# A decoder layer on eight cores: reordered ramp into cross-attention, and ScalarE writes the mask into PSUM for every second head

### What is the reference?

```python
x = x + self_attention(layernorm(x))                    # one head
x = x + cross_attention(layernorm(x), ctx, mask)        # below
x = x + experts(layernorm(x))                           # 8 experts, top 2, gelu
# cross_attention, 16 heads of 16 dims
query, key_, value = heads(x @ wq.T), heads(ctx @ wk.T), heads(ctx @ wv.T)
query, key_ = rope(query), rope(key_)
scores = einsum('bhqd,bhkd->bhqk', query, key_) / sqrt(16)
scores = where(mask == 0, -1e9, scores)
out = (softmax(scores) @ value).joined() @ wo.T
```

### What was edited?

Ramp: `selfO` of the second batch moves from behind step 0 to behind step 1, `x2T` from 4 to 5, with their partners on ScalarE and VectorE. The second batch's keys are sent before all maxima. The first half of a batch's queries waits for the zeroing of that half alone. GpSimd splits the weight WV earlier and zeroes the second half of the queries later, and splits the last keys before a root. ScalarE rounds the second batch's first keys before it copies the values.

Loop: for odd heads from 3, ScalarE copies the transposed mask into the PSUM buffer after the exponential of two heads before, and `scoresT` accumulates onto it without the product with the identity.

```diff
-DURING = {0: [("selfO", 1)], 2: [("values", 1)], 4: [("x2T", 1)], 7: [("queries", 1)],
+DURING = {1: [("selfO", 1)], 2: [("values", 1)], 5: [("x2T", 1)], 7: [("queries", 1)],
...
-                sp.wait_ge(stacks_zeroed, 3 + 2 * b)
+                sp.wait_ge(stacks_zeroed, 2 + 2 * b + c)
...
+            for c in range(C):
+                stack_keys(1, c)
             for g in range(NGROUPS):
                 send_maxima(g)
-                if g == 0:
-                    for c in range(C):
-                        stack_keys(1, c)
...
             split_weight(WQ, 3)
-            zero_queries(0, 1)
+            split_weight(WV, 4)
             root(1, 0)
...
-            split_weight(WV, 4)
+            zero_queries(0, 1)
             mix_keys(1, 0)
             sum_keys(1, 0)
             mix_keys(1, 1)
             split_keys(1, 0)
             sum_keys(1, 1)
+            split_keys(1, 1)
             root(1, 1)
-            split_keys(1, 1)
...
                 a.activation(probs[:, i % NPROBS], scoresT_ps[i % 2][:], ACT.Exp, scale=INV_SQRT_DK).then_inc(
                     probs_ready, 1)
+                if i % 2 and i + 2 < HEADS:
+                    act.wait_ge(probs_ready, i + 1)
+                    a.copy(scoresT_ps[1][:], maskT[:]).then_inc(scoresT_seeded, 1)
...
+            round_keys(1, 0)
             copy_values(0)
-            for c in range(C):
-                round_keys(1, c)
+            round_keys(1, 1)
...
-            during = {0: [lambda: add_self_attention(1)], 1: [lambda: moments(1, 1)], 2: [lambda: normalise(1, 1)],
+            during = {1: [lambda: add_self_attention(1)], 2: [lambda: moments(1, 1)], 3: [lambda: normalise(1, 1)],
...
-                wait(pe, probs_ready, i - 1)
-                for t in range(T):
-                    t_.matmul(scoresT_ps[i % 2][:, t], kstack[0:STACK_END[b], h, t * P:(t + 1) * P],
-                              qstack[0:STACK_END[b], b, h, :],
-                              start=True, stop=False)
-                    last = t_.matmul(scoresT_ps[i % 2][:, t], ident_b[:], maskT[:, t], start=False, stop=True)
+                seeded = i % 2 and i > 2
+                if seeded:
+                    wait(pe, scoresT_seeded, (i - 1) // 2)
+                else:
+                    wait(pe, probs_ready, i - 1)
+                for t in range(T):
+
+                    last = t_.matmul(scoresT_ps[i % 2][:, t], kstack[0:STACK_END[b], h, t * P:(t + 1) * P],
+                                     qstack[0:STACK_END[b], b, h, :],
+                                     start=not seeded and (i != 1 or t == 0), stop=bool(seeded), skip_group_check=True)
+                    if not seeded:
+                        last = t_.matmul(scoresT_ps[i % 2][:, t], ident_b[:], maskT[:, t], start=False, stop=True,
+                                         skip_group_check=True)
```

More of the change, by code:

```diff
@@ L331, in decoder_layer @@
         scoresT_ready = sem("scoresT_ready")
+        scoresT_seeded = sem("scoresT_seeded")
         probs_ready = sem("probs_ready")
@@ L839, in _ @@
             centre(1, 1)
-            during = {2: [lambda: copy_values(1)], 3: [lambda: scale_rows(1, 1)], 4: [lambda: round_out("x2T", 1)],
+            during = {2: [lambda: copy_values(1)], 3: [lambda: scale_rows(1, 1)], 5: [lambda: round_out("x2T", 1)],
                       6: [lambda: round_experts(0)],
```

### Where does the old version spend its time?

One profiled execution on the slowest core, in us unless ns is written; L12 is line 12 of the kernel. 1 busy time (PEld: TensorE's weight loads), 2 busy tenths in 40 slices (PEclk: granted clock), 3 DMA queues, 4 the chain that ended last, 5 costly groups with the idle time before them and its releaser, 6 DMA issues.

```text
span 129.8 us, 2589 instructions; the slowest of 8 cores (126.9 to 129.8 us)
## 1 busy us (share of the span) xinstructions
PE 114.5 (88%) x866; PEld 92.1 (71%) x866; DVE 86.5 (67%) x369; ACT 67.4 (52%) x136; POOL 62.0 (48%) x85
## 2 busy tenths in 40 slices
PE   7997979878479699499999999998996997999991
PEld 2366868768458378377775877866776997899991
DVE  0346747998757983945668868666169789464952
ACT  3006991353546762225478676457544783439710
POOL 8656999385933798647005600018716087600000
PEclk9999999999999999855999999999999999999999
DMA  2999981004992019340512040000040000000202
GB/s 71 219 264 260 305 218 48 3 19 116 180 139 38 0 28 182 43 121 1 162 47 80 1 130 38 1 1 0 6 163 0 0 5 0 0 0 0 86 0 81
DMA packets 8012, 9.91 MB, mean 76 GB/s; under 512 B 1152, under 2 KB 6496, under 8 KB 8000
## 3 DMA queue, kind: packets, MB, share of 16 engines
q1 hardware_dynamic: 7728, 9.49, 29.4%
q10 hardware_dynamic: 272, 0.26, 0.6%
HBM read 6.02 MB, written 0.52 MB: 50 GB/s over the span
## 4 chain that ended last, share of the span: by engine, by line
PE 43%; DVE 19%; issue 16%; POOL 8%; ACT 5%; DMA 5%; SPq 1%; DVEq 0%; POOLq 0%
DVE scores_ps L1047 6%; PE pv_ps L1292 6%; PE scores_ps L1418 5%; PE scoresT_ps L1235 4%; PE work_ps L1251 4%; DVE maxima L1047 4%; PE scoresT_ps L1251 3%; PE work_ps L1226 3%; DMA kstack<-rope 3%; DMA raw_experts<-in_w 2%; PE scoresT_ps L1418 2%; PE work_ps L1418 2%; PE scores_ps L1235 2%; DVE kept L1091 2%; POOL qstack L527 2%
## 5 line engine op out<-in xcount | busy, mean ns | idle before, releaser
L1047 DVE CUSTOM_DVE_ANT_0 scores_ps<-scores_ps,maskN 128x256 f32<-128x256 f32 x64 | 25.5, 449 | 8.9 <-issue 8.6
L748 ACT ACTIVATE probs<-scoresT_ps 128x512 f32<-128x512 f32 x32 | 18.9, 597 | 15.5 <-PE scoresT_ps L1456 14.4
L1453 PE MATMUL scoresT_ps<-qstack,kstack 79*128 79x256 f32 (+1 forms) x64 | 19.6, 368 | 0.3 <-ACT probs L748 0.3
L1434 PE MATMUL scores_ps<-kstack,qstack 79*128 79x256 f32 (+1 forms) x64 | 16.7, 345 | 2.2 <-DVE maxima L1047 2.2
L1456 PE MATMUL scoresT_ps<-maskT,ident_b 128*128 128x256 bf16 x64 | 18.2, 303 | 0.0
L1292 PE MATMUL pv_ps<-const-bfloat16-1.0 128*128 128x512 bf16 x46 | 15.8, 466 | 0.8 <-PEq L1559 0.8
L1434 PEld LDWEIGHTS scores_ps<-kstack,qstack 79*128 79x128 f32 (+1 forms) x64 | 10.8, 208 | 5.8 <-DVE maxima L1047 3.2
L1453 PEld LDWEIGHTS scoresT_ps<-qstack,kstack 79*128 79x128 f32 (+1 forms) x64 | 13.7, 215 | 1.0 <-issue 0.4
L496 POOL TENSOR_TENSOR rs<-var,power_c 128x2 f32<-128x2 f32 x6 | 4.2, 700 | 18.5 <-DVE var L913 18.4
L1456 PEld LDWEIGHTS scoresT_ps<-maskT,ident_b 128*128 128x128 bf16 x64 | 6.6, 103 | 3.6 <-issue 0.6
L1047 DVE DVE_READ_ACCUMULATOR2_ANT maxima<- 128x1 f32 x64 | 9.0, 140 | 0.0
(11 more groups left out here) (299 smaller groups left out, 317.7 us busy)
## 6 DMA issues: line engine op xcount, KB each, us to landing
raw_experts<-in_w SPq DMA_DIRECT2D x4, 512.0 KB, 3.7
kstack<-rope SPq DMA_DIRECT2D x12, 128.0 KB, 3.5
probs<-in_weights SPq DMA_DIRECT2D x5, 256.0 KB, 7.4
qstack<-probs SPq DMA_DIRECT2D x6, 128.0 KB, 4.1
qstack<-rope SPq DMA_DIRECT2D x6, 128.0 KB, 2.9
xr<-in_x SPq DMA_DIRECT2D x2, 256.0 KB, 5.8
vals<-in_ctxT SPq DMA_DIRECT2D x2, 256.0 KB, 8.4
out_dram<-xr SPq DMA_DIRECT2D x4, 128.0 KB, 1.8
```

The costliest lines, as they stand in the source:

```text
L748: a.activation(probs[:, i % NPROBS], scoresT_ps[i % 2][:], ACT.Exp, scale=INV_SQRT_DK).then_inc(probs_ready, 1)
L1047: last = v.tensor_tensor_reduce(ps, ps, maskN[:, t], 1.0, LOWEST, ALU.add, ALU.max, maxima[:, b, t, h:h + 1])
L1434: last = t_.matmul(scores_ps[i % 2][:, t], qstack[0:STACK_END[b], b, h, t * P:(t + 1) * P], kstack[0:STACK_END[b], h, :], start=True, stop ...
L1453: t_.matmul(scoresT_ps[i % 2][:, t], kstack[0:STACK_END[b], h, t * P:(t + 1) * P], qstack[0:STACK_END[b], b, h, :], start=True, stop=False)
```

### How long did it take before?

| | |
|---|---|
| time, median of 3 runs | 133.3 us (132.49 to 134.22) |
| the profiled execution | 131.82 us |
| its slowest core's span (core 0) | 129.8 us |
| spans of cores 0 to 7 | 129.8, 126.9, 127.4, 129.8, 129.8, 127.3, 126.9, 129.0 us |
| their mean granted TensorE clock | 0.974, 1.000, 1.000, 0.972, 0.974, 1.000, 1.000, 0.987 |
| busy on core 0 | PE 114.5, PEld 92.1, DVE 86.5, ACT 67.4, POOL 62.0 us |
| first and last exponential of the loop start | 52.4 and 93.2 us |
| `scores` of two steps four apart start | 71.16 and 75.56 us |
| maxima copy `mrow`, attention copy `att`, on ACT | 0.34 and 0.58 us each |

### What did the forecast say?

TensorE was taken to set the pace wherever the change acts, with ScalarE becoming the loop's limit after it. Gains of 1.2 + 1.8 + 1.7 + 0.4 = 5.1 us led from 133.3 to 128.2 us, range 124.6 to 131.8.

### Faster or slower?

New time over old: 0.9687, so faster.

The changed kernel took 129.12 us (median of 4 runs, 129.01 to 129.41), the kernel before 133.39 us (132.49 to 134.22). The ratio is 0.9687, with a 95% interval of 0.9606 to 0.9768: 3.1% faster, and 4.3 us by the medians. Taken once more beside later experiments it came to 128.05 us and a ratio of 0.9475 (0.9392 to 0.9558); there the kernel before stood at 135.19 us. Medians and ranges are of all executions, while ratios leave out those in which cores were disturbed by a lower clock and ran longer for it.

A forecast was written before the change was run, and what follows sets the result against it.

The forecast's parts named there:

- The earlier first scores: Ramp: of TensorE's 2.26 us idle until GpSimd's low half of a weight is made, 1.2 us counted as gained.
- The wait for the keys: Ramp: VectorE idles 2.14 us for the second batch's keys, then TensorE 1.76 us for a maximum; 1.8 us counted.
- The clock: Ramp: clock drops after both waits (0.83 and 0.57) lose about 1.7 us each; one counted as gained, 1.7 us.
- The seeds: Loop: 15 ScalarE mask copies replace two mask products of 15 heads; four heads 4.2 us against 4.4, 0.4 us gained.
- The rival: Loop: write and handshake per mask copy make four heads take 5.2 us instead of 4.4; 136 us, chance 0.10.

### Why was the prediction right?

The main cause of the measured outcome is the reordered ramp. By itself, without the seeds, it took 128.03 us (ratio 0.9495) and 128.29 us, and the whole change 128.05 us beside the latter. About half of that comes from sending the second batch's keys ahead of the maxima (alone 131.51 beside 134.56 us; undone in the ramp 130.98 us), about half from the rest of the reordering, whose pieces no run took apart. These shares are rough: the intervals of the two ratios (0.9665 to 0.9966 and 0.9617 to 0.9976) are wide. The seeds add nothing to the time as the kernel stands that the runs can tell.

- The prediction was 128.2 us, 124.6 to 131.8; 129.12 us was measured. The causes that it named in the ramp were the right ones, but that its sum came so near is partly luck, since two things that it left out work against each other. It added what was won in the ramp and loop, 5.1 us, and took it to reach the end. On the slowest cores of the profiled executions, 7.0 us were won by the last exponential, and the tail gave 4.7 us of the span back.
- The earlier first scores, counted as 1.2 us: on the six cores of the kernel before whose clock held there, the first scores stood 13.95 us behind the same product of the self-attention, and after the change 12.76 to 12.91 us on the eight cores, so 1.1 us. Right. On the slowest cores they came 2.2 us earlier, since the clock had been low there before (0.62 from 36 to 40 us), which the prediction counted apart. Another 0.9 us, from step 0 to step 8 (12.9 to 12.0 us), it did not count.
- The wait for the keys, counted as 1.8 us: from step 8 to step 10 TensorE needed 4.28 us before and 2.57 us after, so 1.7 us, and nearly the same on every core. Right.
- The clock, counted as 1.7 us, one drop of two, since one might come back elsewhere. Both drops of the ramp went (0.83 and 0.57 to 1.00 and 1.00), and one came, behind the loop (0.50 from 95 to 100 us). Right in count, and near in price: the first drop cost the slowest core before 1.3 us (15.21 against 13.95 us to the first scores), the second 1.6 us (6.36 us from step 10 to step 14, against 4.8 us on the cores whose clock held). Only that core had both.
- The seeds, counted as 0.4 us because ScalarE would take over. Steps 14 to 31 became 0.9 us shorter, in the whole change and with the seeds alone. Steps 10 to 14, though, take 5.6 us in the whole change and 5.1 us in the reordered ramp without the seeds, so 0.4 us is left by step 31: right in size. That ScalarE became the limit isn't shown: from 60 to 80 us its busy time rose from 13.59 to 17.47 us, but TensorE's hardly fell, from 19.53 to 19.45. And the gain didn't reach the end, so this step of the sum failed: with and without the seeds, the reordered kernel needs 58.4 us from the first scores to the gates.
- The rival, that four heads take 5.2 us and the kernel gets slower, didn't come: four heads from step 22 take 4.35 us, against 4.40 before.

What the prediction missed is the tail. VectorE's list put the rounding of the last expert weights ahead of the first batch's gates, and those weights' landing moved less than the loop did: the load went out 6.7 us earlier, but took 5.4 us instead of 3.3, and why is open. VectorE's wait grew from 1.11 to 3.58 us and TensorE's from 1.24 to 3.65 us, and the clock fell behind it. These are the slowest cores; the median of TensorE's wait over the eight cores grew from 1.7 to 2.7 us. Of the 3.65 us, 2.2 us are not the landing: the rounding also starts a subtraction on GpSimd, and the second of the two gate instructions took 2.38 us beside it instead of 0.22 us, as it had in the kernel before (2.42 us). Moving that one instruction, the rounding, behind the second batch's attention rows removed both and gave 123.50 us, with TensorE's clock at 1.00 throughout the profiled execution. There the seeds pay: without them, and with the same move, it took 124.62 us on another chip, and 1.0 us more from the first scores to the gates.

TensorE ran at either of two levels, 2.4 GHz at a granted 1.00 and 1.2 GHz at 0.50, and it was 0.50 behind the 3.65 us of idle time. The Trainium skill, page "TensorE: Matmul & The Clock Gate", section "What's actually happening", says that the clock is gated by how busy the engine has recently been; the trace agrees.

### What carries over to other kernels?

When a change makes a long stage shorter, look at the first in-order list behind it that waits for a transfer: what stands behind that wait, and doesn't need it, gives the gain back. An idle stretch of TensorE can be paid twice, once as it passes and once in the clock behind it: taking out the keys' wait of two microseconds was worth about three. It need not be: all eight cores of the kernel before idled 2.3 us for the weight, and two lost clock behind it, and waits of 1.2 to 2.2 us before the gates left the clock at 1.00 with the ramp alone. Work moved from a full engine to one with idle time can bring less than it weighs: here 0.9 us, from step 14 to step 31, of the 3.6 us by which the 30 products advance TensorE in the whole loop (about 0.12 us each). That the two engines hand over to each other for every tile is a likely reason, but no run shows it.

### What did the runs show of the hardware?

- Two equal VectorE instructions on 128x8 took 0.22 and 2.38 us; the second ran beside a GpSimd subtraction of 2.34 us that started 0.02 us later, and ended with it. In the kernel before the same two took 0.22 and 2.42 us. With the rounding moved, no such subtraction ran beside them, and they took 0.23 and 0.22 us. The Trainium skill, page "GPSIMD Engine Reference", section "Specifications", says that GpSimd shares its SBUF interfaces with VectorE and contends with VectorE's instructions that have two SBUF inputs. The traces agree with it, though no run took this apart by itself.
- The same expert weights, 512 KB to a core, took 3.2 to 4.1 us to land with the reordered ramp alone, and 3.9 to 4.7 us in the whole change, on the same chip. In the first pair of profiles it was 3.1 to 4.2 us before and 3.5 to 5.4 us after. No run explains it.
